# First product's weights and bias issued from ScalarE's queue, and its z half computed behind the next product

### What does this kernel compute?

```python
h = level_emb[levels] * 0.15
x = layernorm(h)
xz = x @ w_in.T + b_in
x_ssm, z = split(xz, 2)                      # 256 columns each
z  = silu(z)
dt = softplus(x_ssm @ w_dt.T + b_dt)
Bm = x_ssm @ w_B.T + b_B
Cm = x_ssm @ w_C.T + b_C
y  = selective_scan(x_ssm, dt, -exp(A_log), Bm, Cm)
...
```

### What does the change do?

The three loads of `w_in` (two halves) and `b_in` are issued by ScalarE ahead of its first operation, and no longer by SyncE between the embedding and the weights of the second product. TensorE computes the z half of the first product behind the second product (step size, B and C), and no longer ahead of the transposes of x. As z still needs the transposed rows, the transposed x gets a buffer of its own, `xs_T`. Sizes, types and VectorE's order are as before.

```diff
+        xs_T = tmp(P, 2 * COPIES).rearrange("p (c m) -> p c m", c=2)
...
             dma(x_int, x_tok).then_inc(ld_tok, 16)
             for k in range(4):
                 dma(emb[k * LEVELS:(k + 1) * LEVELS, :], level_emb).then_inc(ld_emb, 16)
-            for k in range(2):
-                half = slice(k * HID, (k + 1) * HID)
-                dma(pro_w[:, :, half], w_inT[:, half].rearrange("(c p) n -> p c n", p=P)).then_inc(ld_w, 16)
-            dma(bin_b, b_in.partition_broadcast(COPIES)).then_inc(ld_w, 16)
             dma(pro_p[:, :, 0:HID], w_dtT.rearrange("(c p) n -> p c n", p=P)).then_inc(ld_p, 16)
...
         def _(act):
             A = nc.scalar.activation
+
+            for k in range(2):
+                half = slice(k * HID, (k + 1) * HID)
+                nc.scalar.dma_start(pro_w[:, :, half], w_inT[:, half].rearrange("(c p) n -> p c n", p=P)).then_inc(ld_w, 16)
+            nc.scalar.dma_start(bin_b, b_in.partition_broadcast(COPIES)).then_inc(ld_w, 16)
...
             dve.wait_ge(p_xsT, 1)
-            v.tensor_copy(rowsT[:, :, :], misc[:, 0:2 * COPIES].rearrange("p (c m) -> p c m", c=2)).then_inc(p_xsTs, 1)
+            v.tensor_copy(xs_T, misc[:, 0:2 * COPIES].rearrange("p (c m) -> p c m", c=2)).then_inc(p_xsTs, 1)
...
             last.then_inc(p_xs, 1)
-            for k in range(2):
-                last = mm(zbank[0:COPIES, 0:HID], rowsT[:, k, :], pro_w[:, k, HID:], start=(k == 0), stop=(k == 1))
-            last.then_inc(p_z, 1)
             pe.wait_ge(p_x, 1)
...
             for k in range(2):
-                last = mm(ybank[0:COPIES, 0:NP], rowsT[:, k, :], pro_p[:, k, :], start=(k == 0), stop=(k == 1))
+                last = mm(ybank[0:COPIES, 0:NP], xs_T[:, k, :], pro_p[:, k, :], start=(k == 0), stop=(k == 1))
             last.then_inc(p_dbc, 1)
+            for k in range(2):
+                last = mm(zbank[0:COPIES, 0:HID], rowsT[:, k, :], pro_w[:, k, HID:], start=(k == 0), stop=(k == 1))
+            last.then_inc(p_z, 1)
```

### Where does the old version spend its time?

The page is one execution under the profiler, slowest core; times in us unless marked ns, Lnnn a source line. Parts: engine busy times, 40 slices in busy tenths (PEclk is TensorE's granted clock), DMA queues, the critical chain, the costliest instruction groups (busy, mean ns, idle before and its releaser), DMA issues.

```text
span 917.4 us, 17822 instructions
## 1 busy us (share of the span) xinstructions
PE 708.5 (77%) x5348; PEld 455.5 (50%) x5349; DVE 591.2 (64%) x1148; ACT 472.4 (51%) x791; POOL 499.8 (54%) x428
## 2 busy tenths in 40 slices
PE   3143688776868669587785778799999999999992
PEld 1011132232413324133241556688888888888882
DVE  5999979788696886968879263665543333333330
ACT  3243345655456464554643817367755555555550
POOL 3377788766968878787796306342222323222222
PEclk9995677787877777768797888989999999999997
DMA  6999501001121121211202113355532333232322
GB/s 209 298 297 297 143 24 57 26 12 58 48 64 42 36 76 41 64 43 35 64 24 62 47 58 86 91 144 146 152 61 48 48 49 52 47 52 47 47 23 23
DMA packets 63984, 74.30 MB, mean 81 GB/s; under 512 B 5895, under 2 KB 57646, under 8 KB 63664
## 3 DMA queue, kind: packets, MB, share of 16 engines
q1 hardware_dynamic: 51632, 57.90, 21.9%
q0 software_dynamic: 12288, 15.58, 10.1%
HBM read 31.44 MB, written 43.52 MB: 82 GB/s over the span
## 4 chain that ended last, share of the span: by engine, by line
PE 58%; DVE 14%; ACT 9%; issue 6%; POOL 0%; DMA 0%; POOLq 0%; ACTq 0%; DVEq 0%
PE bank L1800 6%; PE bank L1802 6%; PE bank L1801 6%; PE ybank L1719 6%; DVE weights L1232 4%; PE pre L1732 4%; PE pre L1824 3%; PE pre L1826 3%; PE pre L1825 3%; PE ybank L1824 3%; PE ybank L1825 3%; PE ybank L1826 3%; PE bank L1661 2%; ACT arena L874 2%; PE bank L1700 2%
## 5 line engine op out<-in xcount | busy, mean ns | idle before, releaser
L772 POOL DMA_INDIRECT out<-arena x64 | 102.8, 1607 | 226.8 <-DVE arena L1531 197.4
L750 POOL TENSOR_TENSOR weights<-weights,arena 128x512 f32<-128x512 f32 x128 | 184.8, 1445 | 45.5 <-DVE weights L1238 30.2
L1800 PE MATMUL bank<-arena,weights 128*128 128x256 f16 x512 | 141.9, 277 | 14.9 <-issue 7.3
L945 ACT ACTIVATE arena<-bank 128x512 f32<-128x512 f32 x128 | 76.4, 597 | 131.9 <-PE bank L1802 126.9
L1512 DVE SCALAR_TENSOR_TENSOR arena<-arena 128x512 f16<-128x512 f32 x128 | 87.4, 690 | 85.6 <-ACT arena L949 85.3
L1801 PE MATMUL bank<-arena,weights 128*128 128x256 f16 x512 | 141.3, 276 | 0.0
L1802 PE MATMUL bank<-arena,weights 128*128 128x256 f16 x512 | 140.9, 275 | 0.0
L874 ACT ACTIVATE arena<-bank 128x504 f32<-128x504 f32 x100 | 59.4, 594 | 128.4 <-PE bank L1661 125.4
L1661 PE MATMUL bank<-arena 64*128 64x256 f16 x256 | 61.1, 328 | 54.3 <-DVE arena L1155 15.2
L1719 PE MATMUL ybank<-weights,sel 128*32 128x512 f32 x512 | 98.7, 857 | 0.0
L726 POOL TENSOR_TENSOR weights<-weights,arena 128x504 f32<-128x504 f32 x55 | 70.7, 1285 | 49.1 <-DVE weights L1232 47.3
(11 more groups left out here) (285 smaller groups left out, 1602.3 us busy)
## 6 DMA issues: line engine op xcount, KB each, us to landing
dispatch_rows<-weights SPq DMA_DIRECT2D x18, 1192.5 KB, 16.3
arena<-in_w SPq DMA_DIRECT2D x64, 256.0 KB, 3.3
arena<-dispatch_rows SPq DMA_DIRECT2D x33, 265.0 KB, 2.9
out<-rows SPq DMA_DIRECT2D x8, 512.0 KB, 3.2
weights<-in_a_log SPq DMA_DIRECT2D x1, 2048.0 KB, 10.5
weights<-level_scratch SPq DMA_DIRECT2D x1, 1024.0 KB, 5.6
out<-arena POOLq DMA_INDIRECT x64, 3.8
weights<-in_w_inT SPq DMA_DIRECT2D x2, 256.0 KB, 2.9
```

Source lines behind the costliest of these rows:

```text
L750: g.tensor_tensor(pair, pair, c_sb[c % 2].unsqueeze(1).to_broadcast([P, 2, PAIRS]), ALU.mult).then_inc(odd_p, 1)
L772: g.indirect_dma_start(out=out, out_offset=bass.IndirectOffsetOnAxis(tok_i[s][:, k:k + 1], 0), in_=y_sb[s][:, k, :], in_offset=None, compu ...
L1800: mm(o, wh, x_T[s][:, 0, c, :], start=(c == 0), stop=False)
```

### How fast was the old version?

| What | Value |
|---|---|
| time before, median of 3 runs (lowest, highest) | 913.18 us (912.86, 915.55) |
| the profiled execution: its own time, its span | 919.17 us, 917.4 us |
| busy time in the span: PE, DVE, ACT, POOL | 708.5, 591.2, 472.4, 499.8 us |
| prologue, 0 to 46 us: PE, DVE, ACT, POOL busy | 10.88, 34.51, 12.20, 16.19 us |
| scan chunks, 46 to 560 us: PE, DVE, ACT, POOL busy | 367.68, 411.67, 266.40, 371.29 us |
| rest, 560 to 918 us: PE, DVE, ACT, POOL busy | 329.93, 145.04, 193.79, 112.36 us |
| granted clock in the three stretches | 1.00, 0.77, 0.97 |
| first VectorE operation (waits for the embedding) | starts at 4.33 us |
| `w_in` as moved: size of each half, issue to landing | 256.0 KB, 2.9 us |
| `b_in` as moved: size, issue to landing | 256.0 KB, 4.4 us |
| memory traffic in the first of 40 slices (0 to 22.9 us) | 209 GB/s |

### What was expected?

The prediction took a chain from embedding to VectorE's softplus, not an engine's throughput, as the bound. Its terms, -0.64 - 0.21 + 0.8, gave about 0 us (-0.6 to +0.3), so 913.0 us, within 911.0 to 915.0.

### What happened to the run time?

New time over old: 1.0039, so close to no change.

| | before | after |
|---|---|---|
| median, us (lowest to highest, runs) | 913.56 (909.83 to 915.55, 10) | 916.01 (914.75 to 918.84, 10) |
| ratio, 95% interval | | 1.0039 (1.0022 to 1.0055) |
| span of the profiled execution, us | 917.4 | 914.1 |
| first VectorE operation starts, us | 4.33 | 7.25 |
| first scan of the chunks starts, us | 46.26 | 48.13 |

The kernel became slower by about 2.4 us. The two profiled spans say the opposite (914.1 against 917.4): executions of one kernel scatter by several us here, so the place of a loss has to be read from the trace and its size from the medians. The profiled execution of the kernel before is one of the long ones: its own time was 919.17 us.

A forecast was written before the change was run, and what follows sets the result against it.

The forecast's parts named there:

- stop waiting for the bias: Start of the first product: with the loads issued early on their own queue, its 0.64 us wait for the bias goes.
- TensorE's freed time: Ahead of the second product: z leaves the transposes' way, but VectorE's token work lasts until 12.68 us; only 0.21 us won.
- z would then be waited for: VectorE before softplus goes on: z, ready near 16.55 us, brings a new wait of about 0.8 us.
- a shift in the prologue is carried to the end at most whole: From softplus at 17 us to the end: a shift of -0.6 to +0.3 us can at most be carried through.
- the dismissal of the embedding's delay: Kernel start: ScalarE's 768 KB delaying the embedding was held likelier to cost a few tenths; slower had a chance of 0.09.
- The rejected forecast of 916.9 us: Kernel start: the time if the embedding stood behind all 768 KB, 3.8 us at 209 GB/s; slower had a chance of 0.09.
- the new order at about nothing: z behind the second product: 0.21 us won at that product's start, a new z wait of about 0.8 us.
- a second product of 2.29 us against a second product of 2.29 us: Second product after the change: starts 0.85 us earlier, near 12.5 us, and ends near 14.8 us.

### Why the prediction failed

**What the loss is.** The kernel takes 2.4 us longer (916.01 against 913.56, ratio 1.0039), and its main cause is that the first operation of the whole chain waits for the level embedding, which lands 2.7 to 2.9 us later when 768 KB of weights and bias are issued beside it on a second queue. With the same three loads issued a second time as dummies, whose data nothing early in the prologue needs, the embedding was just as late (7.35 us) and the kernel slower (ratio 1.0036, 1.0017 to 1.0055). Moving the loads without touching the order of the products gave 1.0018 (1.0007 to 1.0030). The new order alone, with the loads where they were, gave 1.0014 (1.0002 to 1.0026): a second, smaller cause.

**The sum, at the start of the first scan.** From a second trace of the kernel before (45.27 us) to the changed kernel (48.13 us) it is 2.86 us. By steps, each a difference of the distances in the two timelines: embedding +2.69 (7.25 against 4.56); from there to the first product -0.80, nearly all of it the wait for the bias; first product to the copy of the transposed x -0.11; copy to the sum over the second product +1.03; from there to softplus going on +0.24; all later steps to the first scan -0.19. That is 2.86 us, against 2.45 us measured between the medians. No loss arises behind the first scan: span less first scan is 867.0 us before and 866.0 after. With the loads alone moved the first scan came 1.48 us later, with the order alone changed 1.37 us, together 2.85. That they add up this closely is partly luck, since the embedding landed 0.39 us earlier with the loads alone moved than in the changed kernel.

**What was right.** The forecast said that the first product would stop waiting for the bias (0.64 us): it did. It said that TensorE's freed time would hardly start the second product earlier, since VectorE copies the transposed x only after its token work: in the changed kernel the copy began at 14.71 us, right behind that work and with no wait for the transposes. It said that z would then be waited for, by about 0.8 us (its own rows give 0.87): with the order alone changed it was 0.79 us. In the changed kernel it was 0.39 us, half of the forecast, because TensorE's clock rose within the z product: its matmuls fell from 634 to 380 ns. Its claim that a shift in the prologue is carried to the end at most whole fits the changed kernel (2.86 us at the first scan, 2.45 us in the medians).

**The step that failed** is the dismissal of the embedding's delay: "I hold a few tenths for likelier, since the embedding is small". The danger was named and even priced (3.8 us at 209 GB/s, 916.9 us), and then set aside on the size of the embedding, 128 KB. Measured, the delay was 2.7 to 2.9 us. What counted was not the embedding's own size but what was in flight beside it. In the changed kernel all 768 KB were issued by 2.3 us, while the last embedding load was issued near 2.65 us and landed 4.6 us later. The twenty slices of 0.2 us from 2.4 to 6.4 us sum to 1.2 MB, some 300 GB/s, so 768 KB are worth about 2.6 us there (an estimate): the last embedding load was as late as if it had stood behind all of them. With the loads alone moved, the ratio 1.0018 puts the kernel near 915.2 us; the rest of the way to 916.01 is the new order. The rejected forecast of 916.9 us came close to the measured time partly by luck, as it had the delay too large and the new order at nothing.

The landings show how a small load came to be so late. Before, the four embedding loads landed at 3.18, 3.42, 3.98 and 4.31 us. In the changed kernel the two queues landed in turn: first half of the weights 3.87, embedding 4.10; second half 4.70, embedding 4.91 and 5.79; bias 6.86, last embedding load 7.23. Two other kernels with the loads on ScalarE's queue, and the one with the dummies, show nearly the same turns. When the three loads were held back until only the last embedding load was beside them, that load landed 0.19 us behind the first half of the weights (5.76 and 5.57 us), and the embedding was 1.2 to 1.5 us late. So a small load waited, in the main, for the large load whose turn it was.

The Trainium skill names the sharing in "DMA: Bandwidth & Descriptors", section "Issuing engines are not separate DMA queues": transfers issued by different engines run on the same 16 DMA engines and interleave, and a second issuer saves only the time of issuing. The traces agree: the embedding's median from issue to landing went from 1.7 to 3.4 us. The same page, section "Queues, rings and completion order", says that each DMA engine goes round between the queues that have work, a whole packet at a time. The landings in turn agree with it, if a small load's part on one DMA engine counts as one turn like a large load's; no run here shows what a turn holds. It also says that a completion signal lands only after all earlier writes of that DMA engine, across its queues. Here that can be only part of the delay, since the data themselves were late: SyncE's queue reached 0.15 MB, the size of token ids and embedding, no earlier than 5.1 us, instead of 4.0.

**A term that was not in the sum.** The forecast put the new order at about nothing. With the order alone changed, the first scan came 1.37 us later and the kernel measured 1.0014 (1.0002 to 1.0026). The forecast had set a second product of 2.29 us against a second product of 2.29 us, from its one trace. But in the second trace of the kernel before that product took 1.24 us, and the chain behind it stood 1 us earlier. TensorE's clock is behind it. The matmuls of this product take 687 ns each at the lower level (1.2 GHz) and 406 ns at the higher one (2.4 GHz). Every prologue starts at the lower level (634 ns for a matmul of the first product in all eight traces), and the records of the clock and the durations of the matmuls show when it rises. With z ahead of the transposes it rose 0.8 us ahead of the second product (12.6 us against a start at 13.41), 0.3 us ahead of it, and 0.2 us behind its start, and the product took 1.24, 1.24 and 1.33 us; in the fourth trace of this order, the one that the forecast used, it didn't rise in the prologue, and the product took 2.29 us. With z behind, it rose 3.1 to 4.2 us behind the start of the second product in all three traces, and the product took 2.26 to 2.29 us; with z put between, 1.6 us behind the start, and 1.91 us. That the clock set the product's time is shown by these traces. That the order sets when the clock rises fits all of them but the first, and what TensorE did before: with z ahead it worked without a gap from the first product into the transposes and stood idle for 0.5 us ahead of the second product; with z behind it stood idle for 0.5 us ahead of the transposes and 1.1 to 1.3 us ahead of the second product. No run changed the idle time alone.

**Still open.** How much of the embedding's delay is its share of the DMA engines and how much its completion signal; which of the three loads costs most; whether ScalarE's queue as such costs anything, as the same bytes were never put ahead of the embedding on SyncE's own queue; and whether the embedding as one load instead of four would wait for one large load only. With the three loads held until the token ids had landed they were released at 2.53 us, too early to settle the third: the embedding was still 1.45 us later than in the first trace, and the kernel stayed 1.0036 (1.0021 to 1.0050) above the one before. A longer hold was not tried.

### What carries over to other kernels?

Before a load is moved to a second queue to start earlier, find the first transfer that the chain waits for, and count as its possible delay all bytes that will then be in flight beside it, at the rate that the trace shows: a small load is not safe because it is small. A wait of 0.6 us later in the chain is a poor trade for 2.7 us at its head. It may even go by itself: with the dummies issued and the real loads where they had been, the bias was in time as well, because the start was late. Where a forecast lives on terms of about 1 us, take two traces of the kernel before, and look whether the traced execution is a usual one: this one took 919.17 us against a median of 913.18, and that stood in the table before the forecast was made.

### What was not expected of the hardware?

- Four identical matmul instructions (128x288, f32) took 2.29 us in one execution and 1.24 us in another of the same kernel, 687 and 406 ns each; the wait of VectorE behind them shrank alike, from 2.38 to 1.33 us, so it is real and not a matter of records.
- The clock column reads 1.00 where the profile has no record. Between 20 and 60 us it was 1.00 in one trace and 0.50 in another of the same kernel, and the same 41 matmuls took 8.48 and 8.50 us. Whether a prologue ran at the higher level has to be read from the duration of its matmuls.
- Two queues with work at once landed their loads in turn, small ones of 32 KB and large ones of 256 KB alike: 3.87, 4.10, 4.70, 4.91 us. By 4 us the queue with the small loads had moved 0.06 MB and the other 0.51 MB.
- The distance from the first scan to the end stayed between 866.0 and 868.6 us in six of eight traces (871.1 and 871.4 us in the other two).
